# First looked-up feature's ids repeated by a DMA, id rows cast on ACT, gather ids asked for later

### Which function is being tuned?

```python
e = jnp.stack([tbl_0[ids[:, 0]], tbl_1[ids[:, 1]],
...
               tbl_26[ids[:, 26]]], axis=1)                      # (512, 27, 128)
dot = jnp.einsum('bnd,bmd->bnm', e, e)
z = dot.reshape(512, 27 * 27)[:, [i * 27 + j for j in range(1, 27) for i in range(j)]]
h = jnp.concatenate([z, dense_ctx], axis=1)                      # (512, 367)
h = jnp.maximum(h @ W_top1 + b_top1, 0.0)                        # (512, 512)
h = jnp.maximum(h @ W_top2 + b_top2, 0.0)                        # (512, 256)
y = h @ W_top3                                                   # (512, 1)
```

### What was edited?

The 512 ids of the first looked-up feature are read by a DMA of their own from ACT's queue, one row of 2 KB repeated to 125 partitions (256,000 bytes), into the space of `h1T`, which is otherwise unused until the tower. DVE makes the first `idrel` from there and not from PSUM. PE's `spread_ids(0)` is gone, and so are the wait of `spread_ids(2)` and one count of `ids_spread`. The cast of the twelve id rows moves from DVE to ACT, behind ACT's warm-up activation; their DMA stands second in ACT's queue. The DMA of the gather ids moves from the head of SP's queue to behind the two DMAs of the first half of the first table.

```diff
@@ -157,6 +157,7 @@
         b1_sb = sb("b1_sb", [P, H1C])
         b2_sb = sb("b2_sb", [P, H2C])
         h1T = sb("h1T", [P, 2, H1C, P])
+        first_ids = h1T[:, 0, :, :].rearrange("p c n -> p (c n)").bitcast(I32)
         h2T = sb("h2T", [P, TILES, H2C, P])
         y_sb = sb("y_sb", [P, 2, P])
         ident = sb("ident", [P, P])
@@ -189,6 +190,7 @@
         onehot_by_dve = sem("onehot_by_dve")
         onehot_by_act = sem("onehot_by_act")
         id_rows_loaded = sem("id_rows_loaded")
+        first_ids_loaded = sem("first_ids_loaded")
         id_rows_zeroed = sem("id_rows_zeroed")
         id_rows_ready = sem("id_rows_ready")
         pick_ready = sem("pick_ready")
@@ -318,8 +320,9 @@
                     landed = first_part_loaded if k == 0 and n == 0 else table_loaded[r]
                     sp.dma_start(table[0:SPRAY, r, c, :], src[0:SPRAY, c, :]).then_inc(landed, 16)
                     sp.dma_start(table[SPRAY:ROWS_K, r, c, :], src[SPRAY:, c, :]).then_inc(landed, 16)
-
-            sp.dma_start(ids_sb[:, :, :], ids.rearrange("(p t) f -> p t f", t=TILES)).then_inc(ids_loaded, 16)
+                    if k == 0 and n == 0:
+                        sp.dma_start(ids_sb[:, :, :], ids.rearrange("(p t) f -> p t f", t=TILES)).then_inc(ids_loaded, 16)
+
             for k in range(RING):
                 load_table(k)
 
@@ -408,8 +411,6 @@
 
             def spread_ids(k):
 
-                if k == 2:
-                    pe.wait_ge(first_idrel_ready, 1)
                 if k >= 3:
                     pe.wait_ge(idrel_ready, k - 2)
                 nc.tensor.matmul(spread_ps(k), pick[:, k:k + 1].broadcast_to([P, P]), id_rows_r[:, :],
@@ -525,7 +526,6 @@
             pe.wait_ge(ident_ready, 1)
             pe.wait_ge(pick_ready, 1)
             pe.wait_ge(id_rows_ready, 1)
-            spread_ids(0)
             spread_ids(1)
             warm_up(WARM_AGAIN)
             for k in range(NK):
@@ -591,13 +591,10 @@
             dve.wait_ge(ident_ready, 1)
             nc.vector.tensor_copy(pick[:, :], ident[:, 0:NK]).then_inc(pick_ready, 1)
             zero_pads(slice(0, TILES // 2))
-            dve.wait_ge(id_rows_loaded, 16)
-            dve.wait_ge(id_rows_zeroed, 1)
-            nc.vector.tensor_copy(id_rows_r[0:NK, :], id_rows[0:NK]).then_inc(id_rows_ready, 1)
             zero_pads(slice(TILES // 2, TILES))
             dve.wait_ge(base_f_ready, 1)
-            dve.wait_ge(ids_spread, 1)
-            nc.vector.tensor_scalar(idrel[0:ROWS_K, 0, 0:batch], spread_ps(0)[0:ROWS_K, :], base_f[0:ROWS_K, own(0)], None,
+            dve.wait_ge(first_ids_loaded, 16)
+            nc.vector.tensor_scalar(idrel[0:ROWS_K, 0, 0:batch], first_ids[0:ROWS_K, :], base_f[0:ROWS_K, own(0)], None,
                                     ALU.add).then_inc(first_idrel_ready, 1)
             for k in range(NK):
                 r, b = k % RING, k % 2
@@ -666,9 +663,14 @@
                     nc.scalar.copy(embT[:, tiles, :, LOOKED_UP[k]], src[:, tiles, :]).then_inc(vectors_out, 1)
 
 
+            act.dma_start(first_ids[0:ROWS_K, :],
+                          ids_looked_up[0:1, :].broadcast_to([ROWS_K, batch])).then_inc(first_ids_loaded, 16)
             act.dma_start(id_rows[0:NK], ids_looked_up).then_inc(id_rows_loaded, 16)
             act.wait_ge(chunk_ready, 2)
             nc.scalar.activation(warm[:, :], chunk[:, 0:1], ACT.Square)
+            act.wait_ge(id_rows_loaded, 16)
+            act.wait_ge(id_rows_zeroed, 1)
+            nc.scalar.copy(id_rows_r[0:NK, :], id_rows[0:NK, :]).then_inc(id_rows_ready, 1)
             act.wait_ge(base_f_ready, 1)
             for k in range(NK):
                 r, b = k % RING, k % 2
@@ -676,7 +678,7 @@
                 if k >= 2:
                     act.wait_ge(looked_up, k - 1)
                 if k >= 1:
-                    act.wait_ge(ids_spread, k + 1)
+                    act.wait_ge(ids_spread, k)
                     nc.scalar.activation(idrel[0:ROWS_K, b, 0:batch], spread_ps(k)[0:ROWS_K, :],
                                          ACT.Identity, bias=base_f[0:ROWS_K, own(k)]).then_inc(idrel_ready, 1)
                 for n, c in enumerate(parts(k)):
```

### What does the profiler show before the change?

How to read it: one execution, slowest core, us unless ns; L and a number is a source line. 1 busy time by engine, 2 the same in 40 slices (tenths; PEclk the granted TensorE clock), 3 DMA queues, 4 the chain that set the end, 5 groups by cost and what they waited for, 6 DMA issues and landing times. The chain is left out here.

```text
span 103.9 us, 2661 instructions
## 1 busy us (share of the span) xinstructions
PE 99.8 (96%) x1010; PEld 86.9 (84%) x1010; DVE 79.5 (76%) x239; ACT 70.1 (68%) x149; POOL 62.8 (60%) x69
## 2 busy tenths in 40 slices
PE   5999999999999999999999999998998999999992
PEld 5868888888888888888888799988998999998890
DVE  5899999999999999998999529999554063952022
ACT  4468999689996989949995269789246222941310
POOL 3777777887777777877877777777777600020000
PEclk9999999999999999999999999999999999999999
DMA  2899985888747786579962122232212200000000
GB/s 49 252 261 205 203 221 131 216 193 191 192 103 179 174 222 169 133 167 273 361 204 60 50 67 57 58 73 62 69 51 62 69 25 6 0 7 17 7 0 0
DMA packets 5558, 12.57 MB, mean 121 GB/s; under 512 B 2081, under 2 KB 2821, under 8 KB 5418
## 3 DMA queue, kind: packets, MB, share of 16 engines
q1 hardware_dynamic: 3549, 8.41, 30.6%
q0 software_dynamic: 1952, 3.95, 16.0%
q10 hardware_dynamic: 44, 0.04, 0.2%
HBM read 12.15 MB, written 0.00 MB: 117 GB/s over the span
## 5 line engine op out<-in xcount | busy, mean ns | idle before, releaser
L380 POOL DMA_INDIRECT emb<-in_tbl,ids_sb x60 | 61.4, 1024 | 19.4 <-issue 17.7
L612 DVE TENSOR_SCALAR onehot<-idrel 125x512 fp32r<-125x512 f32 x90 | 32.8, 434 | 0.6 <-ACT idrel L680 0.4
L433 PE MATMUL acc<-onehot,hi 125*128 125x512 f32 x102 | 26.9, 406 | 0.1
L438 PE MATMUL acc<-onehot,lo 125*128 125x512 f32 x102 | 25.1, 389 | 0.0
L438 PEld LDWEIGHTS acc<-onehot,lo 125*128 125x128 f32 x102 | 19.1, 188 | 4.0
L433 PEld LDWEIGHTS acc<-onehot,hi 125*128 125x128 f32 x102 | 18.7, 191 | 3.9 <-ACT hi L688 0.5
L559 DVE COPY pairs<-gram_ps 26x96 f32<-26x96 f32 (+1 forms) x56 | 14.4, 258 | 6.3 <-PE gram_ps L462 4.3
L559 ACT COPY pairs<-gram_ps 26x96 f32<-26x96 f32 (+1 forms) x56 | 13.4, 238 | 7.2 <-PE gram_ps L462 3.6
L666 ACT COPY embT<-acc 128x512 f32<-128x512 f32 (+2 forms) x13 | 13.4, 1047 | 7.0 <-PE acc L438 7.0
L618 DVE TENSOR_TENSOR lo<-table,hi 125x256 fp32r<-125x256 f32 x51 | 18.0, 412 | 0.0
L688 ACT CAST hi<-table 125x1024 fp32r<-125x1024 f32 (+2 forms) x14 | 13.7, 976 | 2.7 <-DMA table<-in_tbl 2.7
(11 more groups left out here) (49 smaller groups left out, 71.9 us busy)
## 6 DMA issues: line engine op xcount, KB each, us to landing
table<-in_tbl SPq DMA_DIRECT2D x8, 480.0 KB
table<-in_tbl SPq DMA_DIRECT2D x3, 600.0 KB
w_sb<-in_W SPq DMA_DIRECT2D x1, 1024.0 KB, 9.1
emb<-in_tbl,ids_sb POOLq DMA_INDIRECT x60, 2.5
w_sb<-in_W SPq DMA_DIRECT2D x1, 512.0 KB, 10.5
table<-in_tbl SPq DMA_DIRECT2D x2, 240.0 KB
pairs<-pairs SPq DMA_DIRECT2D x14, 15.0 KB
table<-in_tbl SPq DMA_DIRECT2D x8, 20.0 KB
```

Of the source, the lines that this page charges most:

```text
L380: pool.indirect_dma_start(emb[:, t % EMB_RING, gathered_features.index(f), :], None, tables[f], bass.IndirectOffsetOnAxis(ids_sb[:, t, f:f ...
L433: nc.tensor.matmul(acc[:, b, 0:batch], hi[0:ROWS_K, b, c, :], one_hot(k, c), start=(c == 0), stop=False)
L438: last = nc.tensor.matmul(acc[:, b, 0:batch], lo[0:ROWS_K, b, c, :], one_hot(k, c), start=False, stop=(c == CHS[k] - 1))
L612: nc.vector.tensor_scalar(one_hot(k, c), idrel[0:ROWS_K, b, 0:batch], float(c), None, ALU.is_equal).then_inc(onehot_by_dve, 1)
```

### What were the times without the change?

| what | value |
|---|---|
| time, median of 3 runs | 106.65 us (105.58 to 107.68) |
| profiled execution: time, span of the trace | 105.69 us, 103.9 us |
| PE busy | 99.8 us (96%), 1010 matmuls |
| DVE busy | 79.5 us (76%) |
| ACT busy | 70.1 us (68%) |
| POOL busy | 62.8 us (60%) |
| gathers (L380), 60 of them on POOL | 61.4 us busy, 1024 ns each; idle before them 19.4 us, of which 17.7 us "issue" |
| one-hot columns by DVE (L612) | 90 x 434 ns |
| chain that ended last | PE 25%, DVE 4%, DMA 3%, issue 2% of the span |

### What was expected?

PE and the gathers meet near 70 us, the gathers with no time to spare; their delay of +1.6 us, less perhaps 0.2 us for quicker late gathers, gives 106.65 + 1.4 = 108.05, rounded down to 107.9 us (106.2 to 109.1).

### What happened to the run time?

Change in run time: +4.4%.

The changed kernel takes 110.92 us (median of four runs, 110.47 to 112.88) against 106.33 us before (105.58 to 107.68): 1.044 times as long, 95% interval 1.037 to 1.051. The forecast was 107.9 us, range 106.2 to 109.1. In the profiled executions the span grew from 103.9 to 108.7 us.

A forecast was written before the change was run, and what follows sets the result against it.

The forecast's parts named there:

- shared with the table half: Kernel start: the new DMA's 256 KB, at 252 GB/s, adds about 1.0 us of transfer, shared with the first table's half.
- the ACT cast of the id rows fits ahead of the first `hi`: Kernel start, ACT: casting the id rows there fits before the first `hi`; no separate time was given for it.
- one-hot columns come earlier without the round through PE: Kernel start: the first one-hot columns can come earlier without passing through PE and PSUM; no separate size given.
- PE's look-ups thus end between 0.5 us earlier and 0.8 us later: End of PE's look-ups: a shift from 0.5 us earlier to 0.8 us later, either inside what the gathers impose.
- the forecast's mechanism: Gathers to the last tile: later gather ids delay the whole row of gathers, and the end moves by that, +1.6 us.
- the same term: First gather: about 1.6 us later, with the gather ids expected between 4.2 and 5.3 us.
- an outcome near 106.1 us as its rival: Gather ids land near 3.5 us, PE's look-ups start over 0.5 us sooner; 106.1 us where gathers do not bind; no separate chance.

### Why was the prediction wrong?

**What was forecast.** The gather ids, moved behind the first table half and sharing the time with 256 KB more, would come about 1.6 us later; the gathers already set the end (PE waited 0.46 us for one at 70.48 us), so the end would move by about 1.4 us. PE's own start would stay within 0.8 us.

**The main cause.** The DMA that repeats 2 KB to 125 partitions, 256 KB in all, came late itself (usable at 6.82 us, 6 us after its issue) and held back every small transfer that the start of the kernel waits for. The twelve id rows stand behind it on ACT's queue: their cast started at 7.25 us and not at 2.62, PE idled 4.87 us for it, and the first `lo` pass started 4.39 us later. From there PE's fixed order carries the delay unchanged through 51.35 us of look-ups, to a span that is 4.8 us longer. With those bytes alone taken out (10 KB in their place, all waits and orders kept) the kernel took 1.011 times the time before, interval 0.997 to 1.024, against 1.044 with them, and the first `lo` pass started at 9.05 us and not 12.56.

**The step that failed: the bytes priced at the mean rate, and for the wrong waiter.** The prediction divided 256 KB by 252 GB/s and got 1.0 us, "shared with the table half", and let it push only the gather ids and the second table half. It said that "the ACT cast of the id rows fits ahead of the first `hi`" without asking when those rows land, although the diff puts their DMA second in ACT's queue. They landed over 4 us later. Nor did the one-hot columns come earlier without the round through PE, as it had it: DVE began them at 7.34 us and not at 4.84, as the row itself was late. So even with the id rows in time the look-ups could not have started before 7.34 us, where they had started at 5.42; they started at 9.71. "PE's look-ups thus end between 0.5 us earlier and 0.8 us later" was the sentence that this made false.

**Why 256 KB took 6 us and not 1.** Three things add up, seen in when DVE could read the row:

| the row is brought | from one row | from 125 different rows |
|---|---|---|
| to 125 partitions at once | 6.82 us | 6.84 us |
| to 120 and to 5 | 6.40 us | 5.55 us |

First, the DMA to 125 partitions runs on few of the 16 engines. With different rows, splitting it into 120 and 5 brings the row 1.3 us sooner. ACT's queue shows the spread: against the kernel before it carried 130 more packets, 125 rows and 5 others, and with the split 145 more, 125 rows and 20 others, as one closing packet for each engine would give it (5, and 15 + 5). Its 2 KB packets in flight at one time say the same: at most 5 but for 0.2 us with the DMA to 125, up to 13 with the split. The Trainium skill, "DMA: Bandwidth & Descriptors", section "Why a DMA increments its semaphore by 16 and not by 1", says that a DMA issued from this queue runs on the largest number of engines, up to 16, that divides its outer size, and that each engine's last write is its count on the semaphore; by this rule it is 5 engines for 125 and 15 for 120. The packet counts agree. In the kernel before, the table loads are cut at 120 rows; the new DMA was not. Second, once it is spread, reading the same 2 KB 120 times is slow in itself: its 2 KB packets took 171 ns on average against 110 ns with different rows, and the row is there 0.85 us later. With the DMA to 125 the packets took 124 and 107 ns, and the row came no later. Third, the bytes themselves: with the DMA split and different rows read, the id rows were still cast at 5.95 us, 1.9 us after the 4.09 us of the kernel without the bytes. That is more than the 1.0 us of pure transfer; table loads, which nobody waited for yet, shared the engines, but no run shows that this is the reason.

**What was right, and why it did not show.** In the kernel before PE did wait 0.46 us for a gather of the last tile, and the chain that ended last began with that gather. With only the gather ids moved and no repeated row, the first gather started 1.21 us later and the kernel took 1.012 times the time (1.002 to 1.022). This fits the forecast's mechanism but does not show it, as PE's first `lo` pass was 1.40 us later in that run too. The forecast read only the tower behind that wait; 128 pair products stand there as well, from 85.63 us on, which changes nothing in its sum. In the changed kernel the same term measured 4.7 us (first gather at 7.77 us and not 3.07), but PE was as late, and at the transposes of the last tile no matmul waited. Putting the gather ids back to the head of the queue gave 0.6 to 0.9 us back (110.05 us), no more than the noise.

**The other side.** The forecast named only an outcome near 106.1 us as its rival. The real rival lay the other way, a start blocked by the new DMA, and had no price.

**What stays open.** Without the bytes the first `lo` pass is 0.9 us later than before; the id rows' place behind another DMA and the later cast (4.09 us against 2.62) are the visible reason, but no run parted them. Between the first pair products and the transposes of the last tile the changed kernel takes 11.34 us and not 10.96, although it waits for no gather there; PE idles 0.23 and 0.28 us near 73 us, which the profile puts down to "issue". The cause wasn't looked for. PE needed the late id rows only for the second feature, but their spreading stands ahead of the first look-up in its program; with the two exchanged, a part of the delay might be saved, which was not tried. How the third share divides between transfer and queueing is not known.

### What carries over to other kernels?

Before a DMA is put ahead of small ones that the start waits for, price it by its own path: how many engines its outer size lets it use (cut 125 into 120 and 5, as the tables here are), what shares them, and who stands behind it in the same queue; bytes over the mean rate (1.0 us here, against 6 measured) is only a floor. Repeating 2 KB to 125 partitions by DMA to save one matmul of 0.77 us and the wait for it replaces a 24 KB load by 280 KB at the moment when nothing else can run. And when two chains meet with 0.5 us to spare, as PE and the gathers here, price a change in both before saying which sets the end.

### What did the runs show of the hardware that was not expected?

A small DMA can be held up by a large one on the other queue. The 55 KB of gather ids, issued first on SP's queue at 0.75 us, let the first gather start at 3.07 us in the kernel before and at 5.13 us when the repeated row was issued on ACT's queue at the same moment. The Trainium skill, "DMA: Bandwidth & Descriptors", section "Issuing engines are not separate DMA queues", says that both run on the same 16 engines and interleave; these two numbers agree.

PE's first 128x512 spread of ids took 0.77 us after 4.87 us of idleness, 0.77 us after 1.71 us in the kernel without the bytes, and 0.77 us in the kernel before, where PE had stood 0.04 us after two microseconds of matmuls; the same matmul took 0.39 us later on. So this slow matmul is not a price of the wait. In each of these runs the matmuls over 512 columns start 0.43 us apart at first and 0.23 us apart afterwards: the step comes near 6.5 us in the kernel before and near 11.7 us in the changed one, in the middle of the first `hi` pass. With only the gather ids moved it came after 9.57 us, and the eight matmuls of that pass took 3.75 us. The granted clock in the rows is 1.00, its upper level of 2.4 GHz, all the time. The Trainium skill, "TensorE: Matmul & The Clock Gate", section "What's actually happening", has an engine that was not busy run at 1.2 GHz and a busy one at 2.4 GHz; the starts at 0.43 and 0.23 us agree with a factor near two, the granted clock of the rows does not show it.
